# Cross-attention: the place of the next keys' transposes among the transposes of the probabilities

**Profiler page.** One profiled execution on the slowest core, in us unless ns is written; L12 is line 12 of the kernel. 1 busy time (PEld: TensorE's weight loads), 2 busy tenths in 40 slices (PEclk: granted clock), 3 DMA queues, 4 the chain that ended last, 5 costly groups with the idle time before them and its releaser, 6 DMA issues. The chain is left out here.

```text
span 2857.1 us, 71741 instructions
## 1 busy us (share of the span) xinstructions
PE 2394.1 (84%) x28837; PEld 1988.4 (70%) x28837; DVE 1632.4 (57%) x3293; ACT 1057.4 (37%) x2279; POOL 770.0 (27%) x742
## 2 busy tenths in 40 slices
PE   3999999999999976757755999996899998854795
PEld 2788888888888863444444888885799997543664
DVE  4666767766777656545637644444455556345623
ACT  1555566655565643303311222221344443211132
POOL 1222222222222214001102443442333332311432
PEclk7999999999999997657767999998899999856897
DMA  4100000000000000000013211111222221004234
GB/s 139 31 16 20 19 19 16 19 17 22 17 19 19 16 2 24 3 4 3 2 39 104 88 56 52 55 55 40 69 67 62 67 63 35 18 4 153 96 99 139
DMA packets 89494, 127.71 MB, mean 45 GB/s; under 512 B 14266, under 2 KB 53604, under 8 KB 88164
## 3 DMA queue, kind: packets, MB, share of 16 engines
q1 hardware_dynamic: 84788, 115.85, 14.3%
q0 software_dynamic: 3840, 8.42, 0.8%
q10 hardware_dynamic: 704, 1.05, 0.2%
HBM read 107.17 MB, written 20.16 MB: 45 GB/s over the span
## 5 line engine op out<-in xcount | busy, mean ns | idle before, releaser
L395 POOL TENSOR_TENSOR xm_cxl<-xm_cx,xm_cxh 128x512 fp32r<-128x512 f32 x64 | 81.7, 1277 | 655.1 <-ACT xm_cxh L567 655.1
L429 PE MATMUL xm_KA<-xa_wkvh,xm_cxh 128*128 128x512 f32 x512 | 212.2, 414 | 17.3 <-POOL xm_cxl L395 16.3
L628 ACT ACTIVATE xm_pr<-xm_sm,xm_neg 128x257 f32<-128x257 f32 x256 | 128.9, 505 | 216.9 <-DVE xm_neg L725 216.9
L429 PE MATMUL xm_KA<-xa_wkvh,xm_cxl 128*128 128x512 f32 x512 | 203.1, 397 | 0.0
L429 PE MATMUL xm_KA<-xa_wkvl,xm_cxh 128*128 128x512 f32 x512 | 202.8, 396 | 0.0
L1845 DVE TENSOR_TENSOR ffn_gate<-ffn_p,ffn_gate 128x512 f32<-128x512 f32 (+1 forms) x100 | 69.1, 691 | 205.5 <-POOL ffn_gate L1759 180.6
L1780 ACT ACTIVATE ffn_gate<-ffn_p 128x512 f32<-128x512 f32 (+1 forms) x100 | 60.0, 600 | 334.3 <-PE ffn_p L1705 334.3
L1759 POOL TENSOR_TENSOR ffn_gate<-ffn_gate,ffn_cb 128x512 f32<-128x512 f32 x88 | 115.2, 1309 | 251.6 <-ACT ffn_gate L1780 251.6
L2374 POOL TENSOR_TENSOR lm_cxl<-lm_cx,lm_cxh 128x512 fp32r<-128x512 f32 x64 | 82.6, 1291 | 254.9 <-DVE lm_cxh L2592 254.9
L764 DVE TENSOR_TENSOR xm_oT<-xm_S,xa_bv 128x512 f32<-128x512 f32 x64 | 44.3, 692 | 152.7 <-PE xm_S L539 152.7
L1705 PE MATMUL ffn_acc<-ffn_w2h,ffn_hh 128*128 128x256 f32 (+1 forms) x432 | 122.6, 284 | 6.7 <-DVE ffn_hl L1852 6.7
(11 more groups left out here) (447 smaller groups left out, 6943.0 us busy)
## 6 DMA issues: line engine op xcount, KB each, us to landing
xm_cx<-in_ctxT SPq DMA_DIRECT2D x64, 256.0 KB, 2.7
lm_cx<-in_ctxT SPq DMA_DIRECT2D x64, 256.0 KB, 3.2
lm_v<-dram_la_v_last SPq DMA_DIRECT2D x64, 136.0 KB, 3.4
ffn_cb<-dram_f_comb SPq DMA_DIRECT2D x32, 256.0 KB
dram_f_rows<-r_blank SPq DMA_DIRECT2D x6, 1028.0 KB, 8.9
q_xg<-dram_f_rows SPq DMA_DIRECT2D x48, 128.5 KB, 2.2
w_raw<-in_f_W SPq DMA_DIRECT2D x24, 256.0 KB, 3.2
q_back<-dram_f_outs SPq DMA_DIRECT2D x16, 256.0 KB, 4.0
```

The lines of the kernel that those rows point to most:

```text
L395: pool.tensor_tensor(cxl[k][:, :, :], cx[k][:, :, :], cxh[k].bitcast(F32)[:, :, :], ALU.subtract).then_inc(cx_cut, 1)
L429: mm = pe.matmul(out, a, b, start=(i == 0), stop=(i == len(flat) - 1))
L628: act.activation(pr[:, j, :], sm[:, j, :], ACT.Exp, bias=neg[:, j:j + 1], accum_out=tot[:, j:j + 1]).then_inc(exp_out, 1)
```

**Timings so far.**

| | kernel before |
|---|---|
| time, median of 3 | 2862.22 us |
| time of the profiled execution | 2858.97 us |
| its span in the trace | 2857.1 us |
| TensorE matmul busy, whole span | 2394.1 us (84%) |
| TensorE matmul busy, 400 to 500 us | 97.64 us of 100 |
| ScalarE busy, 400 to 500 us | 60.54 us of 100 |
| VectorE busy, 400 to 500 us | 71.68 us of 100 |

**Reference program.**

```python
    q = (hidden_states @ Wq + bq).reshape(b, s, NH, HD).transpose(0, 2, 1, 3)     # NH 16, HD 128
    k = (encoder_hidden_states @ Wk + bk).reshape(b, se, NKV, HD).transpose(0, 2, 1, 3)   # NKV 4
    v = (encoder_hidden_states @ Wv + bv).reshape(b, se, NKV, HD).transpose(0, 2, 1, 3)
    ...
    q = _rmsnorm(q, qn_w)
    k = _rmsnorm(k, kn_w)
    scores = jnp.einsum('bhsd,bhed->bhse', q, k) * scale
    scores = scores + attention_mask[:, None, :, :]
    probs = jax.nn.softmax(scores.astype(jnp.float32), axis=-1).astype(q.dtype)
    out = jnp.einsum('bhse,bhed->bhsd', probs, v)
    out = out.transpose(0, 2, 1, 3).reshape(b, s, NH * HD)
    return out @ Wo
```

**Modification.** On TensorE the transposes of the next keys move from behind both halves of the probabilities' transposes to between the two. On ScalarE the copy of each half of the keys follows that of the same half of the probabilities. The helper `keys` takes the half as an argument. No instruction is added or removed.

```diff
                                     for t in range(2):
                                         mm = pe.transpose(KA[h][:, (j * 2 + t) * P:(j * 2 + t + 1) * P], pr[:, 2 * h + j, t * P:(t + 1) * P], ident[:, :])
                                 mm.then_inc(pt_ready, 1)
-                            if has1:
-                                keys_turned(n + 1, (i + 1) % 2)
+                                if h == 0 and has1:
+                                    keys_turned(n + 1, (i + 1) % 2)
...
-                    def keys(n):
-                        for i in range(2):
-                            act.wait_ge(kt_ready, n * 2 + i + 1)
-                            act.activation(kT[:, 2 * i:2 * i + 2, 0:SKM], T[i][:, :].rearrange("p (h t) -> p h t", h=2), ACT.Copy,
-                                           scale=kn[:, 0:1]).then_inc(kt_out, 1)
+                    def keys(n, i):
+                        act.wait_ge(kt_ready, n * 2 + i + 1)
+                        act.activation(kT[:, 2 * i:2 * i + 2, 0:SKM], T[i][:, :].rearrange("p (h t) -> p h t", h=2), ACT.Copy,
+                                       scale=kn[:, 0:1]).then_inc(kt_out, 1)
...
                     squares(1, 1)
-                    keys(0)
+                    keys(0, 0)
+                    keys(0, 1)
...
                             for h in range(2):
                                 act.wait_ge(pt_ready, n * 2 + 1 + h)
                                 act.activation(pT[:, 2 * h:2 * h + 2, :, :], KA[h][:, :].rearrange("p (j t q) -> p j t q", j=2, t=2), ACT.Copy).then_inc(pt_out, 1)
-                            if has1:
-                                keys(n + 1)
+                                if has1:
+                                    keys(n + 1, h)
```

**Predicted.** TensorE was taken to set the loop's pace, busy 97.64 of 100 us. A mean new stall of 0.1 us per sequence, times 64, adds 6 us: forecast 2868 us, range 2860 to 2876.

**Outcome.** Change in run time: +0.27%.

The changed kernel took 2867.6 us (median of 20 runs, 2859.74 to 2872.05), the kernel before on the same chips 2860.1 us (median of 20, 2851.62 to 2862.72). The ratio is 1.0027, 95% interval 1.0019 to 1.0034: slower by 5 to 10 us.

What follows compares the result with a forecast made beforehand.

Steps and rivals of the forecast that it cites:

- 0.1 us a sequence: On the path of the loop: mean loss per sequence, times 64 sequences, 6 us in all.
- TensorE's hole of 0.79 us: Ahead of the probabilities' second transposes, two sequences of four: stays unfilled, as keys wait for VectorE until 505.60, second half starts 505.56.
- the product stalls by about 0.08 us: Product with the values, sequences without a hole: second half of pT lands at about 467.5 us, wanted at 467.42.
- 466.75 + 0.60 + 0.12 = 467.47 against 467.42 us: Same product: last transpose's end, copy of 0.54 to 0.6 us and hand-over, against the demand after 8 of 16 loads.
- the later restart: TensorE, sequences with the hole: resumes 0.05 to 0.1 us later behind VectorE's normalised keys, adding 0.05 us of stall.
- ScalarE, which has a copy of keys between, another 0.05: Sequences with the hole: ScalarE delivers the probabilities about 0.05 us late; stall there 0.1 to 0.15 us in all.
- The half of the keys that is copied last: Keys for the next scores: ends 0 to 0.2 us later, needed later still, so costs nothing.
- The strongest way to the other side: Keys released early fill 0.4 us of the hole in 32 sequences: 13 us back less 6, about 2855 us; faster: chance 0.08.

**Why the prediction was right, and the term that it got wrong.**

The main cause: the second half of the transposed probabilities reaches SBUF too late. ScalarE's copy of it, 0.60 us long, ends 0.90 to 0.95 us behind the first of the product's sixteen weight loads, and the ninth load, the first that needs it, is due at 0.89 us. The product's first half took 0.96 to 1.00 us instead of 0.89, in every sequence of the steady groups. A group of four sequences took 60.96 us instead of 60.65, and the kernel 2867.6 us instead of 2860.1, ratio 1.0027 (1.0019 to 1.0034). With that copy split into two instructions, so that its first head lands 0.15 to 0.21 us earlier, and all else as in the change, the product's first half took 0.89 us again, a group 60.54 us and the kernel 2860.2 us, ratio 1.0000 (0.9987 to 1.0014).

The copy is late for two reasons. In two sequences of four TensorE never waits, and there the keys' eight transposes, put ahead, make the second half of the probabilities end 0.87 us later: 0.06 us are lost. In the other two TensorE has a hole, a wait of 0.8 to 0.9 us between the first transposes of the probabilities and the product, and there it is ScalarE's new order: a copy of keys stands ahead of the copy of the probabilities and holds it back by 0.11 us, which is the whole loss. With ScalarE's old order put back alone the first half of the product took 0.96 us without the hole and 0.89 with it; with TensorE's old order put back alone it took 1.10 and 1.00.

The prediction said 2868 us, from 0.1 us a sequence times 64. The total, the direction and the place of the loss were right; two of the terms came out by luck. Point by point:

- *The keys cannot get into TensorE's hole of 0.79 us, because VectorE releases them no earlier than ScalarE releases the second half.* Right. The hole stands ahead of the keys now, 0.88 us in the same two sequences of four.
- *In the sequences without the hole the product stalls by about 0.08 us.* Right in kind, and measured 0.06 us, but the size owes something to luck. The terms that the prediction names, 466.75 + 0.60 + 0.12 = 467.47 against 467.42 us, give 0.05, and its shorter copy of 0.54 us gives none; 0.08 comes from rounding up to 467.5. The two hand-overs around the copy measured 0.04 and 0.05 us, not 0.12 together, and the ninth load was due after 0.89 us, not 0.94: two errors that nearly cancel.
- *In the sequences with the hole the later restart adds 0.05 us, and ScalarE, which has a copy of keys between, another 0.05, on top of the 0.08: 0.1 to 0.15.* This is the step that failed in its reasoning, though the size came out close. TensorE resumed 0.1 us later, but the product started 3.05 us behind the first transposes as before (3.06), because it had been waiting for ScalarE's first copy of the probabilities all along: the 0.15 us of idle ahead of it in the profile before was slack that took the later restart. So the restart costs nothing. TensorE's order by itself causes no stall there either (0.89 us with ScalarE's old order). The copy of keys ahead causes all of it, 0.11 us.
- *The mean is 0.1 us a sequence, 6 us in all.* The steady groups gave 0.31/4 = 0.08 us, so 64 sequences make 5 us. The loop lost 6.0 us; 0.8 of that stood in the last sequence, whose instructions did not change and where TensorE's granted clock read 0.81 instead of 0.91. The remaining 1.5 us to the medians' difference have no cause shown; the interval allows a difference of 5 to 10 us.
- *The half of the keys that is copied last costs nothing.* Right for the change: the time from the scores to the next transposes stayed at 7.20 to 7.32 us (12.79 in the second sequence, which projects the queries as well). It held because ScalarE's order had moved too. With TensorE's new order and ScalarE's old one, ScalarE idled up to 0.7 us ahead of the second copy, the work behind it came late, and the kernel took 2873.32 us (ratio 1.0050), 61.75 us a group.
- *The strongest way to the other side: keys released earlier fill 0.4 us of the hole and give 13 us back.* Wrong as a price. With the keys normalised and released in two halves, the wait ahead of them fell from 1.11 to 0.59 us, plus 0.18 between the halves, 0.41 us of waiting appeared ahead of the product, and a group stayed at 60.96 us. The hole was not time to be won: ScalarE's chain (scaling the second half, two copies of values, the first copy of probabilities) sets the start of the product in those sequences.

Neither engine's order can be blamed alone. With TensorE's new order and ScalarE's old one a group took 61.75 us. With ScalarE's new order and TensorE's old one the second copy stands behind a copy of keys that, in the sequences without the hole, waits for its own transposes, and the kernel took 2866.57 us (ratio 1.0035), 61.23 us a group. Both together took 60.96 us, and neither 60.65.

**What to carry to other kernels.**

A hole on the busiest engine is worth something only if the next thing that the engine needs is ready earlier too: look for a second wait right behind it; here one of 0.15 us was enough to show it. When work is moved ahead of a transpose whose result goes through another engine, count the slack of that round trip (end of transpose, copy, hand-over) against the consumer's demand; here 0.9 us of slack was spent and 0.06 us was lost where TensorE releases the copy. Look as well at what now stands ahead of it on the copying engine: here one copy of keys cost 0.11 us. Where a copy lands late by less than its own length, try to split it so that the part wanted first lands first; here that took the wait away.

**What the runs showed of the hardware.**

- ScalarE's copy of 512 columns from PSUM took 0.60 us and that of 256 columns 0.38 to 0.41 us, so half the work saves only 0.2 us of latency: about 0.8 ns a column and 0.2 us that do not depend on the width. Yet two halves in a row started 0.26 to 0.28 us apart, and the two cost ScalarE little more than one of full width. For the slope the Trainium skill, "ScalarE: Activation LUTs", Rules for kernel authors, has about 0.83 ns per element, and these rows agree. It puts the fixed part of an activation with a bias operand at about 0.3 us; these copies, without such an operand, show 0.2.
- In the last sequence TensorE stood idle for 3.0 us ahead of its transposes in both kernels, and the granted clock of the tail was 0.91 in one trace and 0.81 in the other. The four transposes behind that idle time took 0.66 us before (the 2.4 GHz level: four such transposes take 0.65 us behind the hole in the steady loop, where the clock reads 1.00) and 1.12 us after (the 1.2 GHz level); the next four took 1.12 us in both. From the first of these transposes to the end of the group it was 13.63 us and 14.43 us, and 13.74 to 14.43 us in the four other variants of the kernel. The Trainium skill, "TensorE: Matmul & The Clock Gate", What's actually happening, describes a clock that idleness throttles and activity releases; the trace agrees in that the drop follows the idle stretch. In the six traces this stretch varied by 0.8 us with the level of the clock, so a difference of that size at such a place is not put down to the change.
